# Job numbers of the relation stage packed into one word and loaded once for eight pairs

**Trace summary.** One profiled execution on the slowest core, in us unless ns is written; L12 is line 12 of the kernel. 1 busy time (PEld: TensorE's weight loads), 2 busy tenths in 40 slices (PEclk: granted clock), 3 DMA queues, 4 the chain that ended last, 5 costly groups with the idle time before them and its releaser, 6 DMA issues.

```text
span 4938.8 us, 110784 instructions
## 1 busy us (share of the span) xinstructions
PE 3435.5 (70%) x28494; PEld 2476.3 (50%) x28494; DVE 2823.4 (57%) x10489; ACT 1578.1 (32%) x4098; POOL 2660.4 (54%) x2838
## 2 busy tenths in 40 slices
PE   3555546666666786666665788877788877788876
PEld 2222224444444464444443666666666666566665
DVE  6555554555555565555556566565556565566666
ACT  1000004555555335555553222222222222222222
POOL 4666635555555345555554555554555554555553
PEclk7666667999998898999997788898889898899898
DMA  2111136666666356666664333333333332333332
GB/s 56 40 38 39 38 125 169 175 176 173 174 174 167 93 154 172 174 174 173 173 174 118 101 102 98 97 98 89 96 99 101 97 99 79 98 95 94 93 97 84
DMA packets 386425, 575.91 MB, mean 117 GB/s; under 512 B 134783, under 2 KB 272433, under 8 KB 386163
## 3 DMA queue, kind: packets, MB, share of 16 engines
q0 software_dynamic: 155264, 442.19, 32.7%
q1 hardware_dynamic: 176106, 123.76, 9.0%
q10 hardware_dynamic: 54794, 6.81, 0.9%
HBM read 531.37 MB, written 41.08 MB: 116 GB/s over the span
## 4 chain that ended last, share of the span: by engine, by line
PE 28%; issue 18%; DVE 18%; another core or an unknown queue 9%; DVEq 9%; ACT 2%; POOL 1%; ACTq 0%; DMA 0%; POOLq 0%; SPq 0%
PE bank L1306 12%; PE bank L1293 5%; DVE ht L1942 4%; DVE region L2007 3%; DVEq L800 3%; PE bank L1281 3%; PE bank L1235 2%; DVE rings L2000 2%; DVE region L1952 2%; DVE ht L1929 2%; PE bank L1223 1%; PE bank L1268 1%; DVEq L785 1%; DVE rings L2068 1%
## 5 line engine op out<-in xcount | busy, mean ns | idle before, releaser
L687 POOL DMA_INDIRECT gring<-h_rows,gidx x1248 | 1190.1, 954 | 897.3 <-issue 477.3
L1306 PE MATMUL bank<-rings 128*128 128x96 f32 x6192 | 956.5, 305 | 412.9 <-ACT rings L1389 140.0
L1306 PEld LDWEIGHTS bank<-rings 128*128 128x128 f32 x6192 | 845.5, 212 | 639.4 <-issue 388.0
L2000 DVE TENSOR_TENSOR rings<-bank,gring 128x256 f32<-128x256 f32 x1548 | 652.0, 422 | 647.8 <-issue 467.6
L1389 ACT ACTIVATE rings<-rings 128x512 f32<-128x512 f32 x774 | 487.5, 630 | 1629.5 <-DVE rings L2000 1083.6
L653 POOL DMA_INDIRECT gring<-kv_rows,gidx x512 | 485.7, 949 | 472.7 <-PE bank L1223 255.5
L1942 DVE CUSTOM_DVE_ANT_0 ht<-bank,rings,ht 128x128 f32<-128x128 f32 x1024 | 357.8, 349 | 626.4 <-remote 415.7
L653 POOL DMA_INDIRECT ht<-kv_rows,gidx x512 | 485.7, 949 | 388.5 <-PE bank L1223 210.4
L2007 DVE TENSOR_TENSOR region<-region,bank 128x192 f32 x1548 | 535.5, 346 | 233.0 <-PE bank L1306 130.5
L1430 ACT ACTIVATE ht<-ht,ntop 128x129 f32<-128x129 f32 x1024 | 413.6, 404 | 708.0 <-DVE ntop L1942 567.9
L628 POOL DMA_INDIRECT edge_records<-rings x416 | 409.8, 985 | 267.7 <-issue 154.0
(11 more groups left out here) (313 smaller groups left out, 4386.5 us busy)
## 6 DMA issues: line engine op xcount, KB each, us to landing
rings<-node_in_window_T SPq DMA_DIRECT2D x256, 128.0 KB
rings<-edge_attr_T SPq DMA_DIRECT2D x1548, 16.0 KB
gring<-h_rows,gidx POOLq DMA_INDIRECT x1248
kv_rows<-rows SPq DMA_DIRECT2D x50, 258.0 KB
ht<-h_rows SPq DMA_DIRECT2D x75, 128.0 KB
gring<-kv_rows,gidx POOLq DMA_INDIRECT x512
ht<-kv_rows,gidx POOLq DMA_INDIRECT x512
region<-edge_records SPq DMA_DIRECT2D x13, 576.0 KB, 6.9
```

Source lines behind the costliest of these rows:

```text
L687: g.indirect_dma_start(out=gring_r[:, 2 * u + k, :], out_offset=None, in_=h_d[l], in_offset=bass.IndirectOffsetOnAxis(ap=gidx_r[:, half, 2 ...
L1306: ins = pe.matmul(b[:, (2 * k + c) * SEG:(2 * k + c + 1) * SEG], prod[:, slot % RL, (2 * k + c) * P:(2 * k + c + 1) * P], one, start=True, ...
L2000: return v.tensor_tensor(prod[:, p % RL, k * D:(k + 1) * D], weights, row, ALU.mult)
```

**Starting point.**

- time, median of 3 runs: 4941.19 us (4931.59 to 4949.36)
- profiled execution, own time / span: 4940.67 us / 4938.8 us
- PE busy: 3435.5 us (70%)
- DVE (VectorE) busy: 2823.4 us (57%)
- POOL (GpSimd) busy: 2660.4 us (54%)
- ACT (ScalarE) busy: 1578.1 us (32%)

**Reference program.**

```python
for l in range(3):
    edge_w = edge_attr @ nn_w.T + nn_b              # 53125 x 256
    msg = relu(x[src] * edge_w)
    out = x @ root[l] + bias[l]
    for r in range(3):
        s = segment_sum(where(edge_type == r, msg, 0), dst)
        out = out + (s / max(cnt[r], 1)) @ W[l][r]
    x = out
```

**Change tried.** The table holds one 32-bit word for a pair: two windows of 7 bits, two places of 4 bits, the landed count of 8 bits. Eight words are loaded at the first of every eight pairs' turn, into one of two sets of eight registers. Each use of a number shifts and masks its register; the base of the layer is added to the landed count where it is waited for. The making of the table on VectorE has more steps (shifts and ors on 260 or 520 numbers in one partition).

```diff
-HREC = HALF + HALF + HALF // 2
-PREC = 5
+HREC = HALF // 2
+WBITS, PBITS, LANDBITS = 7, 4, 8
+PLACE_AT, LAND_AT = 2 * WBITS, 2 * WBITS + 2 * PBITS
+LASTWIN = NWP - 1
...
         def job_registers(eng):
 
-            sets = [[eng.alloc_register(f"job{h}_{i}") for i in range(PREC)] for h in range(RL)]
-
-            counts = [eng.alloc_register(f"landed{h}") for h in range(RL)]
-
-            def load(p, base):
-                regs = sets[p % RL]
-                eng.reg_load(regs, job_t[:, p * PREC:(p + 1) * PREC])
-                eng.reg_alu(counts[p % RL], regs[4], LANDMASK, ALU.bitwise_and)
-                if base:
-                    eng.reg_add(counts[p % RL], counts[p % RL], base)
+            sets = [[eng.alloc_register(f"job{h}_{i}") for i in range(U)] for h in range(2)]
+
+            def load(p):
+                n = min(U, JOBC // 2 - p)
+                eng.reg_load(sets[p // U % 2][0:n], job_t[:, p:p + n])
+
+            def field(p, at, bits):
+                return (eng.snap(sets[p // U % 2][p % U]) >> at) & ((1 << bits) - 1)
 
             def window(p, k):
-                return eng.snap(sets[p % RL][k], min_val=0, max_val=NWP - 1)
+                return nc.s_assert_within(field(p, k * WBITS, WBITS), 0, LASTWIN,
+                                          skip_runtime_bounds_check_because="the tables hold places of node groups only")
 
             def place(p, k):
-                return eng.snap(sets[p % RL][2 + k], min_val=0, max_val=TU - 1)
+                return field(p, PLACE_AT + k * PBITS, PBITS)
 
             def landed(p):
-                return counts[p % RL]
+                return field(p, LAND_AT, LANDBITS)
...
-            step(v.tensor_copy(tab_job[:, :, 0:2], winj_f.rearrange("o (p k) -> o p k", k=2)))
...
-            tiles = tab_tile.rearrange("o (p k) -> o p k", k=2)
-            step(v.tensor_scalar(tab_job[:, :, 2:4], tiles, TU - 1, None, ALU.bitwise_and))
-            step(v.tensor_scalar(tab_job[:, :, 4], tiles[:, :, 1], 1, None, ALU.logical_shift_right))
-            after()
-            tell("tab", v.tensor_scalar(tab_job[:, :, 4], tab_job[:, :, 4], 1, None, ALU.add))
+            step(v.tensor_copy(tilej_i, winj_f))
+            after()
+            wins = tilej_i.rearrange("o (p k) -> o p k", k=2)
+            pairs = tab_tile.rearrange("o (p k) -> o p k", k=2)
+            firsts, seconds = winj_i[:, 0:JOBC // 2], winj_i[:, JOBC // 2:JOBC]
+            step(v.tensor_scalar(lands, pairs[:, :, 1], 1, None, ALU.logical_shift_right))
+            step(v.tensor_scalar(firsts, pairs[:, :, 0], TU - 1, PLACE_AT, ALU.bitwise_and, ALU.logical_shift_left))
+            step(v.tensor_scalar(seconds, pairs[:, :, 1], TU - 1, PLACE_AT + PBITS, ALU.bitwise_and, ALU.logical_shift_left))
+            step(v.tensor_scalar(tab_job, wins[:, :, 1], WBITS, None, ALU.logical_shift_left))
+            after()
+            step(v.tensor_scalar(lands, lands, 1, None, ALU.add))
+            step(v.tensor_tensor(firsts, firsts, seconds, ALU.bitwise_or))
+            step(v.tensor_tensor(tab_job, tab_job, wins[:, :, 0], ALU.bitwise_or))
+            after()
+            step(v.tensor_scalar(lands, lands, LAND_AT, None, ALU.logical_shift_left))
+            step(v.tensor_tensor(tab_job, tab_job, firsts, ALU.bitwise_or))
+            after()
+            tell("tab", v.tensor_tensor(tab_job, tab_job, lands, ALU.bitwise_or))
...
-            load_job(0, l * GPAIRS)
+            load_job(0)
...
                 if new:
-                    v.wait_ge(s_land, landed(p))
+                    v.wait_ge(s_land, landed(p) + l * GPAIRS)
...
-                if p + 1 < RPAIRS:
-                    load_job(p + 1, l * GPAIRS)
+                if p % U == U - 1 and p + 1 < RPAIRS:
+                    load_job(p + 1)
```

More of the change, by code:

```diff
@@ L414, in build @@
         winj_f, tilej_f, free_f = made(1, JOBC), made(1, JOBC), made(1, GPAIRS)
+        lands, winj_i, tilej_i = made(1, JOBC // 2, I32), winj_f.bitcast(I32), tilej_f.bitcast(I32)
         assert table_at[0] <= TU // 2 * KVW
@@ L446, in build @@
         tab = rings[0:1, after_stage:after_stage + TAB + 2 * JOBC].bitcast(I32)
-        tab_job = tab[:, 0:HALVES * HREC].rearrange("o (p i) -> o p i", i=PREC)
+        tab_job = tab[:, 0:HALVES * HREC]
         tab_free = tab[:, HALVES * HREC:TAB]
```

**Effect.** New time over old: 1.0096, so slower.

The changed kernel took 4984.57 us (median of 10, 4972.0 to 4999.54) against 4936.53 us for the kernel before beside it (10, 4925.66 to 4954.68). The ratio is 1.0096, 95% interval 1.0077 to 1.0114: about 48 us slower. The profiled execution took 4996.34 us, with a span of 4994.4 us. Other chips ran the kernel before at other levels (4885.66 us on one), so the experiments are compared by their ratio to the kernel before on the same chip. Experiments 1 to 3 ran on that chip, 4 and 5 on one where the kernel before took 4936.6 us. Only the kernel before ran on both, so that a ratio carries over from chip to chip is assumed and not shown.

A forecast was written before the change was run, and what follows sets the result against it. VectorE's queue, held by job loads, was taken to delay ScalarE and PE; afterwards PE's work and the gathers limit many pairs. 4941 - 150 + 3 = 4794 us, forecast as 4795 us, between 4650 and 4930.

The forecast's parts named there:

- the worth of the loads: Relation stage, VectorE: loads drop from 258 to 33 a layer, so 400 of 467.6 us idle before products leaves.
- the net: VectorE in the relation stage: about 265 us gained after added register operations, somewhat over half, 150 us, reaching the end.
- 400 us of idle to win: PE in the relation stage: about 19% of its time idle, some 400 us, the most that could be won.
- The price of a field: VectorE's queue: one more 67 ns operation per place or window, two for the landed count; about 0.35 us a pair.
- half of it behind busy tiles: VectorE's queue: half of the added 0.35 us a pair is hidden, leaving 135 us over 774 pairs.
- The rival: VectorE's queue: loads already hidden, three more register operations a field, 1.0 us a pair; about 5020 us; slower 0.09.
- The longer making of the table: Making of the job table on VectorE: more steps cost about 3 us, once.

The follow-up runs named there:

- Experiments 1 to 3: 1: kernel before, four pairs' plain numbers a load, 0.9937; 2: changed kernel, load every pair, 1.0174; 3: first plus nine spare register instructions a pair, 1.0209.
- 4 and 5: 4: kernel with four pairs' plain numbers a load, plus nine spare register instructions at pair's end, 1.0278; 5: instead four, ahead of places and windows, 0.9977.

**Why the prediction was wrong.**

The forecast was 4795 us, faster with a chance of 0.86; the change made the kernel about 48 us slower (4984.57 against 4936.53 us, ratio 1.0096).

**Main cause.** The packed form puts nine more register operations a pair (5.8 before, 14.8 after) into VectorE's queue, and they cost more than the loads they replace were worth. With the loads cut to a quarter and nothing else changed the kernel ran at 0.9937 of the kernel before. With nine further register instructions a pair added to that, on spare registers and without any packing, it ran at 1.0209. So their number alone is enough to turn a gain of 31 us into a loss; neither shifts and masks as such nor a chain between register and use is needed for it. The changed kernel lies between, at 1.0096: relative to the kernel with few loads and plain numbers, 1.0096 / 0.9937 = 1.016, or 79 us, if ratios of two chips may be compared. VectorE did not wait longer for it (881 us of idle time ahead of products and sums before, 874 us after). Its tiles moved apart: with three register operations ahead of each in place of one they overlap less, and the same tiles take 1371.73 us in place of 1311.00 us in a stage that grew by 56 us.

**The step that failed: the worth of the loads.** The prediction took seven eighths of the 467.6 us of "issue" idle ahead of the products, 400 us, as time that leaves VectorE, and somewhat over half of the net (150 of 265 us) as reaching the end. By that share the loads were to give some 226 us and the fields to take back 76 us. The first term carries nearly the whole miss: idle time whose last cause is the queue is not time that is won when the queue gets faster. With three quarters of the loads gone, the queue spent 544 us less on loads, but VectorE's idle time ahead of products and sums went from 881 us only to 862 us (on another chip, whose times are 1% shorter anyway): issue fell by 251 us, and waits for PE and for others rose in its place. 31 us reached the end in place of 226 us. PE was busy 968 of 1200 us before; its idle time ahead of the relation product, 412.9 us before, was 374.9 us with few loads. That PE had 400 us of idle to win said nothing on whether VectorE's load was what kept it idle. The kernel with few loads took away three quarters of them and not seven eighths.

**The price of a field was too low on the queue, and came out near at the end by luck.** The prediction said one more operation for each place or window and two for the landed count, six in all, 0.35 us a pair (six of 67 ns are 0.40 us), half of it hidden. The traces have nine more: two for each of four fields and one for the count. A field takes the shift and mask as one operation and two more at the tile's own line, where before there was a single operation of 67 ns. And the 67 ns did not hold: with 14.8 a pair, 439 register operations took over 150 ns each and 264.8 us together, against 21 and 3.4 us before. The forecast 135 us for 774 pairs left them out altogether. Some are on the path: the chain of waits, where it can be followed, has 0.70 us steps at lines of the fields. PE's wait for the one-hot, which VectorE makes behind the sums, went from 76.4 to 181.0 us. Of its 135 us the forecast let 76 us reach the end, and the ratios give 79 us. They agree because too few operations, priced too short, met too large a share: nine spare ones cost 129 us.

**Where the instructions stand did not save them.** The hope behind "half of it behind busy tiles" was that a queue's work hides. With all nine at the end of the pair, where the load had stood, the kernel ran at 1.0278, no better than with them spread between the tiles (1.0209). In the block at the end they delay the next product: 662.3 us of "issue" stand ahead of the products, while the sums wait only 59.6 us. Spread out, each can hide in part behind the tile in front of it; that this makes the spread form the cheaper one is argued, since the two ratios hardly differ beyond their intervals.

**The rival.** The prediction's way to slower (three more register operations a field, loads hidden behind waits, 5020 us) named the right mechanism: both of its halves were seen, the loads mostly hidden and the operations costly, at nine rather than fifteen a pair. It was given 9 in 100; the evidence against it was a single row of "issue" idle.

**The small terms.** The longer making of the table was priced at 3 us; it measured 1.9 us, and the stage began no later. The granted clock was 0.89 before and 0.86 after in the same stretch of 1200 us; that stretch held 1.3% less PE work, and the relation product averaged 309 ns in place of 305. The clock seems to have followed VectorE's queue: in the one profile of each, the stage ran at 0.89 with few loads and at 0.86 with nine spare register operations a pair added on VectorE and PE's program untouched. PE's own time for the same 10,748 matmuls rose by 21.0 us in the changed kernel, in a stage that grew by 56 us; how much of that reached the end is open.

**What stays open.** Why register operations take 0.7 us at times ("slow operations" are those of over 150 ns). A load in every pair does not drive them off (223.3 us), nor does another place in the pair (292.8 us). SyncE shows the same at the same size in the kernel before already (register operations over 150 ns: 296.7 us there, 301.3 us after), and two thirds of VectorE's slow operations in the changed kernel have a slow one of SyncE within 2 us, though so have 54 in 100 of all its register operations. Instruction packets rise with the count (queue q14: 138 before, 187 after, 8 KB each in the trace), so a lack of instructions is one reading. The trace does not favour it: 16 in 100 of the slow operations start within 2 us behind such a packet, and 14 in 100 of all register operations do. The Trainium skill, page "Runtime: NRT & Kernel Launch", section "Instruction fetch mechanics", says that fetch is hidden because the sequencer dispatches more slowly than its memory is filled; if so, it is not the fetch. No run here tells these apart, nor whether taking the records of a profile has a part in them. How much of the nine instructions' cost is the slow operations and how much their plain 40 to 77 ns is settled only in part. Four of them brought 144.6 us of slow operations and only 0.4%, with the tiles as close as before; nine moved the tiles apart, and 76 of their 129 us are VectorE's longer busy time. The shift of the median distances between tiles, times their number, gives about 72 us of these 76 (an estimate), and it needs no slow operation; the other 53 us of idle time may be either.

**What to carry to other kernels.**

Before replacing a load by arithmetic on registers, count the instructions that a use really becomes, address included, and compare both in the queue; taking away three quarters of the loads of 0.6 to 1.2 us a pair was worth 0.6% here, and nine further register operations a pair cost 2.7%. Look at the distance from one tile's start to the next as well as at idle time: here the loss stood in tiles that no longer overlapped. Read "issue" idle as an upper bound: ask which wait stands right behind it, since the time moves there first. If a queue's loads are to go, load more plain numbers at once rather than packed ones, as long as registers last: here 0.9937 against 1.0096.

**What the runs showed of the hardware.**

The time of a register load goes by how many numbers and where they start, not by their number alone. In the kernel before, every fourth load of five numbers, the one that starts at a multiple of 16 bytes of the table, took about 595 ns and the other three about 1183 ns (194 and 565 of 774; 15 took neither). One number took 303 ns, eight aligned ones 597 ns, twenty 1351 ns. These are the rows for one number (L800, the packed word loaded for every pair) and for twenty (L798, the plain numbers of four pairs).

```profile
L800 DVEq TENSOR_LOAD <-attn_only x774: 4/303/969, 2670.8 to 4923.2; - x194
```

```profile
L798 DVEq TENSOR_LOAD <-attn_only x195: 745/1351/4757, 2679.0 to 4823.1; - x195
```

The Trainium skill, page "Runtime: NRT & Kernel Launch", section "Instruction fetch mechanics", gives about 200 ns a register even in bulk, for loads that the page describes as coming from HBM. That would be an estimate of 4.0 us for twenty numbers. The table here lies in the memory of partition 0, and the trace has 1351 ns, 68 ns each, so the figure does not carry over to such loads.

Register operations of VectorE and SyncE can take ten times their usual 30 to 77 ns. On VectorE, in this stage, they came with the count: those of over 150 ns made 5.8 us in all at 6.8 a pair of 2.8 us, 144.6 us at 10.8, 264.8 us at 14.8. That is no threshold for every queue: SyncE had 296.7 us of them in the kernel before at 5.5 a pair.

VectorE's tiles of 350 to 420 ns overlap by some 80 ns where one register operation stands ahead of each (340 and 262 ns from start to start) or two (334 and 270 ns), and less where three do (374 and 313 ns).
